# Opening on one DMA queue, 64x64 products on four quarters of TensorE's array, and cross attention ordered by pairs

**Profiler page.** One profiled execution on the slowest core, in us unless ns is written; L12 is line 12 of the kernel. 1 busy time (PEld: TensorE's weight loads), 2 busy tenths in 40 slices (PEclk: granted clock), 3 DMA queues, 4 the chain that ended last, 5 costly groups with the idle time before them and its releaser, 6 DMA issues.

```text
span 176.2 us, 4729 instructions; the slowest of 8 cores (174.0 to 176.2 us)
## 1 busy us (share of the span) xinstructions
PE 163.4 (93%) x1680; PEld 138.6 (79%) x1680; DVE 122.4 (70%) x357; ACT 120.7 (69%) x373; POOL 94.3 (54%) x119
## 2 busy tenths in 40 slices
PE   7549999999999999999989999989999999999773
PEld 2137899999989989888978888878788678789673
DVE  0059337978284566899989888654899999676651
ACT  3314265776964784374658899869698899994981
POOL 1026412626745089739577386588255788454700
PEclk9965579999999999999999999999999999999997
DMA  4997006800000070000000101100001000110011
GB/s 85 227 251 234 3 0 186 271 26 4 0 0 4 0 242 2 0 6 0 4 2 15 34 15 33 32 4 0 4 2 43 16 4 0 35 30 4 2 33 30
DMA packets 11117, 8.28 MB, mean 47 GB/s; under 512 B 4779, under 2 KB 9686, under 8 KB 11094
## 3 DMA queue, kind: packets, MB, share of 16 engines
q1 hardware_dynamic: 10660, 7.38, 15.3%
q10 hardware_dynamic: 434, 0.59, 1.9%
HBM read 6.66 MB, written 0.26 MB: 39 GB/s over the span
## 4 chain that ended last, share of the span: by engine, by line
PE 80%; DVE 6%; DMA 5%; issue 3%; ACT 2%; POOL 1%; SPq 0%; DVEq 0%; ACTq 0%; POOLq 0%
PE bank L633 10%; PE bank L564 8%; PE bank L537 8%; PE bank L587 6%; DMA XC<-in_x 5%; PE bank L598 5%; PE bank L681 5%; PE bank L721 5%; PE bank L577 4%; PE bank L746 4%; PE bank L710 4%; PE bank L612 3%; PE bank L494 3%; PE bank L773 3%; PE bank L694 2%
## 5 line engine op out<-in xcount | busy, mean ns | idle before, releaser
L1357 POOL TENSOR_TENSOR Pr<-Pr,rc 128x512 f32<-128x512 f32 x16 | 16.7, 1042 | 19.5 <-DVE rc L1064 19.4
L1373 POOL TENSOR_TENSOR qr<-rab 128x512 f32<-128x512 f32 x16 | 20.4, 1285 | 11.7 <-DVE rab L1111 11.7
L871 ACT ACTIVATE Pr<-bank,mx 128x128 f32<-128x128 f32 x64 | 22.6, 377 | 2.0 <-DVE mx L1059 2.0
L954 ACT ACTIVATE Pf<-bank,fb,rn 128x64 f32<-128x64 f32 x64 | 20.7, 416 | 1.3 <-DVE fb L1168 1.2
L1111 DVE TENSOR_TENSOR rab<-bank,RT 128x1024 f32<-128x1024 f32 x16 | 19.2, 1218 | 0.2 <-ACT sq L933 0.2
L564 PE MATMUL bank<-KT,QP 128*128 128x128 f32 x128 | 17.0, 277 | 0.0
L860 ACT ACTIVATE QP<-bank 128x512 f32<-128x512 f32 x16 | 9.6, 601 | 10.3 <-PE bank L537 9.9
L564 PEld LDWEIGHTS bank<-KT,QP 128*128 128x128 f32 x128 | 15.9, 191 | 0.6
L1069 DVE COPY PT<-bank 128x512 f32<-128x512 f32 x16 | 10.9, 683 | 5.3 <-PE bank L577 4.2
L1367 POOL TENSOR_TENSOR Pf<-Pf,fr 128x256 f32<-128x256 f32 x16 | 9.8, 616 | 8.4 <-DVE fr L1175 8.2
L1074 DVE COPY VC<-bank 128x512 f32<-128x512 f32 x16 | 10.8, 679 | 4.6 <-PE bank L587 3.9
(11 more groups left out here) (147 smaller groups left out, 516.2 us busy)
## 6 DMA issues: line engine op xcount, KB each, us to landing
W<-in_wqkv SPq DMA_DIRECT2D x2, 768.0 KB, 5.9
VX<-V SPq DMA_DIRECT2D x16, 64.0 KB, 2.1
W<-in_w SPq DMA_DIRECT2D x2, 341.0 KB, 7.4
pack<-in_pack SPq DMA_DIRECT2D x1, 552.0 KB, 9.3
Wv<-in_wv SPq DMA_DIRECT2D x2, 256.0 KB, 6.4
Wout<-in_wout SPq DMA_DIRECT2D x1, 512.0 KB, 8.3
Wo<-in_wo SPq DMA_DIRECT2D x2, 256.0 KB
XC<-in_ctx SPq DMA_DIRECT2D x2, 128.0 KB, 5.9
```

What stands on the lines that cost most here:

```text
L871: last = act.activation(Pr[:, u4, i, :], sv[:, i, :], ACT.Exp, bias=mx[:, u4, i:i + 1], accum_out=sm[:, u4, i:i + 1])
L954: last = act.activation(Pf[:, j % 2, c, e, :], bank[BANK["s"][i]][:, c * SEQ:(c + 1) * SEQ], ACT.Exp, bias=fb[:, j % 2, n:n + 1], scale=rn ...
L1357: pool.tensor_tensor(Pr[:, n % 4, :, :], Pr[:, n % 4, :, :], rc[:, n % 4, :, None].to_broadcast([P, 4, KEYS]), ALU.mult).then_inc(s_pn, 1)
L1373: return pool.tensor_tensor(qr[:, j % 2, w, :, :].rearrange("p h (s d) -> p h s d", s=2), cos, sin, ALU.add)
```

**Old kernel.**

| what | value |
|---|---|
| time, median of 3 runs | 177.27 us (176.86 to 178.34) |
| the profiled execution's own time | 177.98 us |
| span of its slowest core (core 1) | 176.2 us |
| spans of the 8 cores | 174.0 to 176.2 us |
| mean granted TensorE clock, by core | 0.955 to 0.969 |
| busy: TensorE, VectorE, ScalarE, GpSimd | 93%, 70%, 69%, 54% |

**Reference program.**

```python
h = layernorm(x)                                     # 64 batches x 64 tokens x 128, no scale or bias
# cross attention, 16 heads of 64
xn = layer_norm(ctx, g_media, b_media)
ln = layer_norm(h, g_latent, b_latent)
q = heads(ln @ Wq) * 64 ** -0.5
k, v = split(concatenate([xn, ln], axis=1) @ Wkv)    # 128 keys, the 64 of ctx masked
x = x + tanh(g_xattn) * (softmax(mask(q @ k.T)) @ v @ Wout + bout)
# two layers on layernorm(x), then x = x + tanh(g_ffn) * result
def layer(x):
    q, k, v = split(shift_token(x) @ wqkv)           # 8 heads of 64
    q, k = rotary_xpos(l2norm(q) * qs, l2norm(k) * ks)
    x = x + (softmax(causal(8 * q @ k.T)) @ v) @ wo
    h = layernorm(shift_token(x)) * lg + lb
    a, g = split(h @ w1 + b1)                        # 341 each
    return x + (a * gelu(g)) @ w2 + b2
```

**Modification.** All opening loads of tokens and of the query and key weights are issued from the SyncE queue, the weights in three parts instead of two halves. The opening has 21 warm-up products instead of 13, then the query-key products of heads in twos, each on the two row halves of the array in turn. The row statistics of two pairs are taken at once. Of the layers' products, scores and mixed values of a tile are issued in one stage that goes round all four 64x64 quarters of the array, with even and odd heads in separate banks; the rows of wo are permuted on the host to fit. The shifted tile for the MLP is made of four 64x64 products. Cross attention's unit n is now pair n // 4, heads n % 4 // 2, batch n % 2 of the pair. TURN and BANK are new throughout.

```diff
-WARM_UP = 13
+WARM_UP = (21, 2, 3)
...
-        A_GROUP_BANK = (0, 6, 1, 7)
-        A_ORDER = (0, 2, 1, 3)
+        QK_BANKS = (slice(0, 2), slice(6, 8))
...
-            half = NB // 2
-            for i, b in enumerate((slice(0, half), slice(half, NB))):
-                if i == 1:
-
-
-                    r = slice(HPB // 2, HPB)
-                    sp.dma_start(WqT[:, r, :], wqT[:, r, :]).then_inc(s_wq[1], 16)
-                    sp.dma_start(WkT[:, r, :], wkT[:, r, :]).then_inc(s_wk[1], 16)
+            def load_tokens(i):
+                b = slice(i * NB // 2, (i + 1) * NB // 2)
                 sp.dma_start(XC[0:SEQ, b, :], ctx_t[b].rearrange("b s d -> s b d")).then_inc(s_in[i], 16)
                 sp.dma_start(XC[SEQ:P, b, :], x[b].rearrange("b s d -> s b d")).then_inc(s_in[i], 16)
+
+            def load_query_weights(i, r):
+                sp.dma_start(WqT[:, r, :], wqT[:, r, :]).then_inc(s_wq[i], 16)
+                sp.dma_start(WkT[:, r, :], wkT[:, r, :]).then_inc(s_wk[i], 16)
+
+            load_tokens(0)
+            load_query_weights(0, slice(0, 2))
+            load_query_weights(1, slice(2, 4))
+            load_tokens(1)
+            load_query_weights(2, slice(4, 8))
...
-                g = A_ORDER[k]
-                pe.wait_ge(s_wq[k // 2], 16)
-                pe.wait_ge(s_wk[k // 2], 16)
-                r = slice(64 * (g // 2), 64 * (g // 2) + 64)
-                for i in range(4):
-                    hb = 4 * (g % 2) + i
-                    last = nc.tensor.matmul(bank[A_GROUP_BANK[g]][:, i * P:(i + 1) * P], WqT[r, hb, :], WkT[r, hb, :],
-                                            start=True, stop=True)
+                pe.wait_ge(s_wq[min(k, 2)], 16)
+                pe.wait_ge(s_wk[min(k, 2)], 16)
+                wait(pe, s_av, k - 1)
+                two = banks[:, QK_BANKS[k % 2], :]
+                for hb in (2 * k, 2 * k + 1):
+                    c = slice(hb % 2 * P, (hb % 2 + 1) * P)
+                    for e in range(2):
+                        r = slice(64 * e, 64 * e + 64)
+                        last = nc.tensor.matmul(two[:, e, c], WqT[r, hb, :], WkT[r, hb, :], start=True, stop=True)
                 last.then_inc(s_pa, 1)
...
-                s, hh, b4 = n // 8, n % 8 // 4, n % 4
+                t, hh, b = n // 4, n % 4 // 2, n % 2
                 at_bank = bank[take("S", n)]
-                keysT_ready(pe, 2 * s + b4 // 2)
+                keysT_ready(pe, t)
...
-            def score_product(i):
-
-                j, e = i // 2, i % 2
+            def score_product(j):
+
                 if j == 0:
                     pe.wait_ge(s_cb, 2)
-                at_bank = bank[take("s", i)]
-                nc.tensor.matmul(at_bank[:, 0:256].rearrange("p (c k) -> p c k", c=4), identb[:, :],
-                                 causal[:, None, :].to_broadcast([P, 4, SEQ]),
-                                 start=True, stop=False, skip_group_check=True)
+                of_heads = []
+                for e in range(2):
+                    of_heads.append(bank[take("s", 2 * j + e)])
+                    nc.tensor.matmul(of_heads[e][:, 0:256].rearrange("p (c k) -> p c k", c=4), identb[:, :],
+                                     causal[:, None, :].to_broadcast([P, 4, SEQ]),
+                                     start=True, stop=False, skip_group_check=True)
                 pe.wait_ge(A["fqe"], j + 1)
                 pe.wait_ge(A["fke"], j + 1)
-                r = slice(64 * e, 64 * e + 64)
                 for c in range(4):
                     for b in range(2):
-                        last = nc.tensor.matmul(
-                            at_bank[64 * b:64 * b + 64, c * SEQ:(c + 1) * SEQ],
-                            FT[r, c, 64 * b:64 * b + 64], FT[r, 4 + c, 64 * b:64 * b + 64],
-                            start=False, stop=(c == 3), skip_group_check=True)
-                last.then_inc(SC[e], 1)
+                        for e in range(2):
+                            r, to = slice(64 * e, 64 * e + 64), (b + e) % 2
+                            part = nc.tensor.matmul(
+                                of_heads[e][64 * to:64 * to + 64, c * SEQ:(c + 1) * SEQ],
+                                FT[r, c, 64 * to:64 * to + 64], FT[r, 4 + c, 64 * to:64 * to + 64],
+                                start=False, stop=(c == 3), skip_group_check=True)
+                            if c == 3 and b == 1:
+                                part.then_inc(SC[e], 1)
...
-            def values_mixed(i):
-                j, h = i // 2, i % 2
-                pe.wait_ge(TPE[h], j + 1)
-                if h == 0:
-                    pe.wait_ge(s_vx[j % 4], 32 * (j // 4 + 1))
-                at_bank = bank[take("o", i)]
-                for c in (2 * h, 2 * h + 1):
+            def values_mixed(j):
+
+                of_heads = []
+                for hh in range(2):
+                    pe.wait_ge(TPE[hh], j + 1)
+                    if hh == 0:
+                        pe.wait_ge(s_vx[j % 4], 32 * (j // 4 + 1))
                     for b in range(2):
-                        for e in range(2):
-                            r = slice(64 * e, 64 * e + 64)
-                            at = (c % 2) * P + 64 * b
+                        for to, e in ((0, 0), (1, 1), (0, 1), (1, 0)):
+                            if len(of_heads) == e:
+                                of_heads.append(bank[take("o", 2 * j + e)])
+                            r, c = slice(64 * e, 64 * e + 64), 2 * hh + to
+                            at = hh * P + 64 * b
                             values = V[r, j % 4, 2 * c + e, :] if e == b else VX[r, j % 4, c, :]
-                            last = nc.tensor.matmul(at_bank[r, at:at + 64], values,
+                            part = nc.tensor.matmul(of_heads[e][64 * to:64 * to + 64, at:at + 64], values,
                                                     PTf[r, c, 64 * b:64 * b + 64], start=True, stop=True)
-                last.then_inc(OP[h], 1)
+                            if hh == 1 and b == 1 and to != e:
+                                part.then_inc(OP[1 - to], 1)
...
-                nc.tensor.matmul(at_bank[:, 0:DIM // 2], ident, y[:, 0:DIM // 2], start=True, stop=True)
-                nc.tensor.matmul(at_bank[:, DIM // 2:DIM], shift, y[:, DIM // 2:],
-                                 start=True, stop=True).then_inc(M["h"], 1)
+                for h, moved in enumerate((ident, shift)):
+                    c = slice(h * DIM // 2, (h + 1) * DIM // 2)
+                    for b in range(2):
+                        r = slice(64 * b, 64 * b + 64)
+                        last = nc.tensor.matmul(at_bank[r, c], moved[r, r], y[r, c], start=True, stop=True)
+                last.then_inc(M["h"], 1)
...
-            warm_up(WARM_UP)
-            for k in range(2):
-                qk_products(k)
-                keys_transposed(k, k, bank[FIRST_KEYS_BANK[k]])
-            qk_products(2)
-            warm_up(3)
+            warm_up(WARM_UP[0])
+            qk_products(0)
+            warm_up(WARM_UP[1])
+            for t in range(2):
+                keys_transposed(t, t, bank[FIRST_KEYS_BANK[t]])
+            qk_products(1)
+            warm_up(WARM_UP[2])
             for q in range(4):
...
-            act.dma_start(WqT[:, 0:HPB // 2, :], wqT[:, 0:HPB // 2, :]).then_inc(s_wq[0], 16)
-            act.dma_start(WkT[:, 0:HPB // 2, :], wkT[:, 0:HPB // 2, :]).then_inc(s_wk[0], 16)
```

More of the change, by code:

```diff
@@ L45 @@
 TURN = {
[L46 to L55, removed]
@@ L80 @@
[L80 to L88, removed]
@@ L139 @@
[L139 to L143, removed]
+    "row_stats": [213],
+    "wv_high": [234, 266],
+    "qk_product": [None, None, 238, 246],
+    "wv_low": [246, 376],
+    "qk_high": [None, None, 251, 259],
+    "scores": [257, 274, 357, 376, 397, 444, 461, 526, 667, 703, 837, 855, 926, 1000, 1017, 1091],
@@ new lines @@
+    "queries_out": [None, None, None, None, 319, 330, 342, 353, 562, 609, 644, 652, 735, 743, 819, 828],
+    "row_rstd": [324],
+    "reciprocals": [327, 411, 422, 472, 568, 580, 715, 766, 813, 818, 967, 1040, 1051, 1213, 1217, 1270],
+    "normalised": [None, None, 339, 348],
+    "weights_high": [344, 449, 647, 727, 1025, 1642, 1693, 1773],
+    "bias_gated": [353],
+    "probs_normalised": [359, 416, 432, 476, 572, 589, 767, 784, 817, 861, 971, 1044, 1088, 1218, 1234,
+        1305],
+    "keys_transposed": [None, None, 393, 424],
@@ new lines @@
+    "add_bias": [397, 739, 1018, 1081],
+    "keysT_out": [None, None, 420, 459],
+    "probs_transposed": [429, 437, 479, 510, 696, 743, 789, 808, 882, 983, 992, 1082, 1164, 1249, 1266,
+        1325],
+    "probsT_out": [442, 462, 503, 570, 744, 756, 803, 822, 970, 1041, 1075, 1110, 1183, 1294, 1338, 1360],
+    "keysT_low": [None, None, 474, 533],
+    "cross_mixed": [489, 498, 583, 592, 765, 778, 906, 915, 1048, 1061, 1134, 1143, 1301, 1314, 1374, 1383],
```

(121 more changed lines are left out.)

173 lines of the change are left out of this document (55 added, 118 removed), and 46 rows, old and new, of the table BANK.

**After the run.** Change in run time: -4.6%.

| what | before | after |
|---|---|---|
| time, median of 4 runs each | 177.06 us | 169.25 us (168.53 to 169.82) |
| ratio of times | | 0.954 (0.948 to 0.961) |
| profiled execution: its own time, span of its slowest core | 177.98, 176.2 us (core 1) | 169.82, 167.9 us (core 2) |
| first scores begin, 8 cores | 23.5 to 25.7 us | 15.5 to 16.6 us |
| last product of cross attention begins, 8 cores | 95.4 to 97.6 us | 86.2 to 88.8 us |

The account below looks back on a forecast made before the run. The prediction took TensorE, busy 93% of the span and carrying 80% of the last-ending chain, to set the end. Terms 3.5 (opening) + 3 (quarters) + 0.5 (shifted tiles) = 7.0 us: 177.3 to 170.3 us, range 167.0 to 174.5.

Parts of the forecast that it names:

- Opening, 3.5 us by the clock and the warm-up products: Opening: eight more warm-up products keep the clock high, query-key products halve, VectorE then bounds; 3.5 us saved.
- 3.5 for the layers: Layers: perhaps 3 us arriving from the four quarters, and some 0.5 us from shifted tiles in 64x64 pieces.
- the first scores near 22 us: Opening: VectorE, busy 5.5 of the 6 us after 13 us, bounds it; scores begin near 22, not 25.7 us.
- the query-key products were to halve again: Opening: alternating the two halves of the array's rows should halve the 1.98 us for four query-key products.
- the one queue as the danger: Opening: first tokens and all weights share one queue, so first weights land some 3 us later and the clock falls.
- Price of a warm-up product, 0.44 us: Opening: eight more warm-up products of 0.44 us each fill TensorE's idle gap, to about 10.3 us.
- Quarters, 4.5 us of TensorE time: Layers' score and value groups, 19.5 us: four array quarters side by side take off a quarter, 4.5 us.
- Perhaps 3 us arrive at the end.: Layers: of the quarters' 4.5 us, perhaps 3 us shorten the kernel.
- full VectorE and ScalarE: Layers: VectorE busy 54 and ScalarE 57 of 66 us, so not all TensorE time saved arrives.
- Pair-by-pair cross attention: 0.: Cross attention: going pair by pair moves work but removes none; 0 us.
- The way to the other side, 178.5 us: Whole kernel: weights later, clock falls all the same, issuing sets the 64x64 rate; then 178.5 us; chance of slower 0.05.

**Why the prediction was right, and where its steps missed.**

The forecast was 170.3 us from 177.3; measured was 169.25 us against 177.06. The sum came out near, but its terms were 3.5 for the opening and 3.5 for the layers, and the chip divides them otherwise. That it came so near is in part luck: the largest single part, 4.6 us for the new order of the loads, stood in no term of it, while other parts gave less than their sizes.

**Main cause.** The opening's loads now come in the order of need: the first tokens reach VectorE at 5.1 us instead of 10.8 on the slowest core (5.3 instead of 9.0 in the median of the cores). With the loads alone put back where they were, and TensorE kept busy by filler, the changed kernel took 173.81 us instead of 169.25, and its first scores started at 20.6 to 22.2 us instead of 15.5 to 16.6. In the kernel before they had started at 23.5 to 25.7 us. By ratios to the kernel before (0.980 and 0.954) that is 4.6 of the 8.1 us.

**Opening, 3.5 us by the clock and the warm-up products.** The direction was right and the mechanism incomplete. The kernel before with more warm-up products, so that the clock stays at 1.0, took 174.4 us, a ratio of 0.987: 2.2 us. In the changed kernel the clock counts for less: with 8 warm-up products in place of 21 TensorE ran slow on all eight cores by 10 us and until 11.3 us or later (four query-key products took 1.10 to 1.23 us instead of 0.71), and the kernel took 169.74 us, 0.5 us more, with intervals that overlap. The step that failed was to take VectorE's start as given: the forecast put the first scores near 22 us because VectorE is busy after 13 us. With the old loads and a full clock they did come there, at 21.0 to 22.4 us in the kernel before and at 20.6 to 22.2 us in the changed one. But VectorE had been waiting for tokens until then, and that wait is what the new order of loads shortens, by 5.7 us on the slowest core. It stood in the profile of the kernel before: the largest idle of VectorE was 9.79 us, ended by the DMA of the tokens. A smaller step: the query-key products were to halve again by alternating the row halves. With a full clock their first four took 1.16 us without the alternation and 0.71 with it.

The forecast even named the one queue as the danger, with the first weights 3 us later. They came earlier: TensorE took them at 8.1 us without a wait, where it had waited until 10.2; their first part is also smaller now, half of what the first load brought before. Sharing between the queues explains the tokens. Before, 128 KB of x took 8.4 us from issue to landing while 512 KB of weights were issued on ScalarE's queue at the same time; on one queue, in the order of need, it takes 4.3 us. By the Trainium skill, page "DMA: Bandwidth & Descriptors", section "Issuing engines are not separate DMA queues", DMAs issued from different engines run on the same 16 DMA engines and interleave. The traces here agree: from 1 to 10 us the DMA engines moved 178 GB/s with two queues and 172 with one (slowest core of each), so the second queue brought no bandwidth of its own, and it delayed the tokens.

**Price of a warm-up product, 0.44 us.** The first ones do cost about 0.44 us (13 in 5.73 us), later ones half: ten in 2.33 us with the old loads put back. So 21 of them end at 8.1 us and not at 10.3. It did no harm, as the weights were there.

**Quarters, 4.5 us of TensorE time.** Under-sized. The forecast took a quarter off, on the reading that a row of 1.08 us holds eight products of 128x64; it holds sixteen (32 records), or 0.54 us for eight, so it gives no measure of the part that is not streaming, and the quarter was a guess. That part was paid per group, and the change also halves the number of groups; the forecast saw the quarters but not that. Sixteen products now take 0.62 us, and scores and values together went from 20.85 to 12.06 us busy, 8.8 us less. With the same joined stages but mostly two quarters, the scores took 7.8 us against 10.9 before and 5.6 after (cores with a full clock), so 3.1 us of their 5.3 come from joining and 2.2 from the quarters. These sums by line overstate the whole: with two quarters TensorE's total busy time rose by only some 2.2 us. By the Trainium skill, page "TensorE: Matmul & The Clock Gate", section "The mechanism" of its part on packing small matmuls, products on different tiles of the array overlap, and a weight load overlaps running products only in other row groups. The score rows agree: 30 records in 0.91 us with one row half after the other, 32 in 0.62 us with the halves in turn. But the row halves are not all of it: in the kernel before, eight value products with the row halves in turn on a diagonal took 0.61 us, as long as eight score products in one row half. Which overlap gives the gain is not shown.

**"Perhaps 3 us arrive at the end."** The size holds: with two quarters again, the cores took 167.45 us in the median instead of 165.2 (2.2 us), and the two shortest of its five executions averaged 171.1 us, 2.7 us more by the ratio of times. In the other three, 173.2 to 173.5 us, the slowest core had a mean clock of 0.968. The reason given, full VectorE and ScalarE, is what the windows show at the widest gap: in 132 to 136 us they are busy 3.7 and 3.8 of 4 us and TensorE 1.84.

**What was left out.** Idle TensorE has a price in clock. Two idle stretches of 1.1 us within 3 us in the second layer were followed by a granted clock of 0.5 on five of the eight cores of the profiled execution, on the slowest one until about 142 us. With filler products in them, no core's clock fell there in the profiled execution, and the kernel took 168.18 us, 0.5% less, an amount that the intervals don't settle.

**"Pair-by-pair cross attention: 0."** Not tried by itself. The parts measured on the opening add to 6.8 us (2.2 and 4.6) of 8.1. What is left, 1.3 us, is what all the rest of the change gives between two kernels with the old loads and a full clock in the opening (0.987 and 0.980), and it is less than the 2 to 3 us of the quarters. One cost is in sight: the changed kernel with the old loads fell to a granted clock of 0.5 in the second layer on six of eight cores of its profiled execution, and the kernel before with more filler kept a mean clock of 0.994 or more on all. If the parts add, that fall and the rest of the new order take 1 to 2 us back; how this divides is open. One candidate was tried: GpSimd's waits for loads cost 2.2 us on the slowest core's TensorE, but with them moved back the kernel took 168.09 us, a ratio of 0.952 against 0.954, which is not clear of noise.

**The way to the other side, 178.5 us.** All three of its conditions failed: the weights came earlier, the clock held in the opening, and sixteen 64x64 products took the 0.62 us of eight, so that issuing did not set their rate.

**What to carry to other kernels.**

Read what the first engine of the chain waits for before pricing the engine that looks slow: a wait for a DMA at the start can be worth more than the clock, and a second queue that carries something needed later can delay what is needed first, as it did here. When small products are packed onto the array, count the groups too, as joining two groups saved more busy time in the scores here (3.1 us) than the additional quarters did (2.2). And look where the freed time goes: if it becomes idle time of TensorE in pieces of 1 us, check the granted clock behind it on every core, as the slowest core makes the time.

**What the runs showed that was not expected.**

- Two idle stretches of 1.1 us, with 0.8 us of work between them, were enough for a fall to 0.5 on some cores and not on others: in the profiled execution core 2 fell and core 6, with the same two gaps, kept 1.00.
- The granted clock reads 1.00 from the start of the trace, while the first warm-up products took twice as long as the later ones (13 in 5.73 us, ten in 2.33 us). With only eight of them, core 2 read 1.00 throughout the opening while its query-key products took 1.23 us instead of 0.71. In the first microseconds the duration of a known product tells more than that column.
- The cores differ in when their loads land, and less so in the new order: before, the tokens reached VectorE at 6.9 to 10.8 us, depending on the core, and after at 5.0 to 5.6 us.
